# Down by seven products of quarters for the first 36 inner tiles, its weight sums on GpSimd

## The chip, the cores and the metric

The kernel runs on all 8 cores of one Trainium2 chip. The cores exchange nothing: each computes one half of the 2048 rows of one of the 4 batch entries, so 1024 rows a core. The metric is the device time of the slowest core in microseconds (us). Engines go by their short names: PE is TensorE, DVE is VectorE, ACT is ScalarE, POOL is GpSimd, SP is SyncE, which only issues DMAs here.

## The reference

```python
    x = L0_attn_Z_in                                   # (4, 2048, 2048)
    x = x + _layernorm(_L0_attn_ref(_layernorm(x, axis=-1), ...), axis=-1)
    x = x + _layernorm(_L0_ffn_ref(_layernorm(x, axis=-1), ...), axis=-1)

    def _L0_ffn_ref(x, gate_w, up_w, down_w, gate_s, up_s, down_s):
        xf = x.reshape(b * s, h)                       # h = 2048
        g = jnp.einsum('th,ih->ti', xf, gate_w) * gate_s   # i = 5632
        u = jnp.einsum('th,ih->ti', xf, up_w) * up_s
        hdn = jax.nn.silu(g) * u
        out = jnp.einsum('ti,hi->th', hdn, down_w) * down_s
```

The attention layer in front of the MLP is the same in both kernels and is not shown.

## The kernel before

The inner dimension of 5632 is cut into 44 inner tiles of 128. Gate and up are computed in pairs of inner tiles: number m = 2p is the gate weights of pair p, m = 2p + 1 its up weights, 44 numbers in all. A number is a 256 x 2048 weight matrix, seen as 2 x 2 quarters A11, A12, A21, A22 (each 128 rows of the output, 1024 of the hidden dimension); the normed input, `bop`, is seen as 2 x 2 quarters B11 to B22. Instead of eight products of quarters the kernel makes seven, numbered as in the table `PROD`: product 1 is A11 B11, product 2 A12 B21, product 3 S4 B22, product 4 A22 T4, product 5 S1 T1, product 6 S2 T2 and product 7 S3 T3. S1 to S4 are sums of weight quarters (`combos`, DVE, 128x1024 bf16), T1 to T4 sums of input quarters, made once. A product is 8 matmuls of 128x512 (`product`). Results are put together from three PSUM banks: ACT copies an intermediate result out (`copied`), DVE joins another one to it (`joined_up`), and from there the gate half goes through SiLU on ACT (`silu`) and the up half is multiplied on DVE with the scale and SiLU's result into `hdn` (`gated`). The numbers m = 0 and 1 are computed plainly, ahead of the loop.

Down multiplies `hdn` (the stationary side, 128 inner x 128 rows) with down's weights (moving, 128 x 512 columns). `BLKS` cuts the 44 inner tiles into nine blocks of 4 and one of 8. `down(b, tt)` computes row tile tt of block b in four PSUM banks, 4 x 4 matmuls, and DVE adds the four banks to the f32 sum `acc` in one instruction of 128x2048 (`acc_add`). The eight `down` calls of a block stand between the gate/up products of the next block, by the table `n_d` in the main loop. The last block is computed behind the loop, with the final norm and the store between its row tiles.

All orders are written out by hand. Each engine runs its own list in order (class `Prog`), and an instruction may wait for tokens of other engines; whatever stands behind a waiting instruction on its engine waits too. The weights are f32 in memory and are cast to bf16 by DMAs that POOL issues: one DMA for the four quarters of a number (`load_w`, 3 slots of `wr`, issued when product 3 of the number three before is done) and one for each inner tile of down (`load_dw`, 6 slots of `dwb`). POOL does nothing else in the loop. SP loads the inputs, spills and stores.

## Time and profile before

| | |
|---|---|
| time, median of 3 runs | 1045.38 us (1044.9 to 1103.56) |
| span of the profiled execution, slowest core | 1045.2 us |
| spans of the 8 cores | 1040.1 to 1045.2 us |
| PE busy | 1010.1 us, 97% |
| DVE busy | 595.1 us, 57% |
| ACT busy | 289.1 us, 28% |
| POOL busy | 52.8 us, 5% |
| granted TensorE clock, mean of core 0 | 0.992 |

The span runs from the first to the last instruction of the profiled execution. An engine's busy time is the union of its instructions' durations; instructions that only wait, branch or signal do not count. The durations of matmuls overlap, since a matmul starts before the one ahead of it has ended, so the distance between starts is what one costs. The attention layer takes the first 185 us, the loop over gate, up and down lasts until about 979 us, the rest is the last block of down with the final norm.

### The profile page before, as it was taken

The numbers are of one execution on the slowest core, as the hardware profiler recorded it, in microseconds if no ns is written. First come the engines' busy times: TensorE is split into PE (matmuls) and PEld (weight loads), VectorE is DVE, ScalarE is ACT, GpSimd is POOL, SyncE is SP. The second block draws the span as 40 slices with busy tenths as digits, with TensorE's granted clock in tenths as the row PEclk, the third lists the DMA queues.
The fourth block names the chain that finished last, engine by engine and source line by source line (L and its number), as shares of the span: only waits on it lengthen the run. The fifth ranks groups of instructions, "written<-read, shape, count | busy, mean of one in ns | idle before, by whom it ended". The sixth has DMA issues, their size and how long they took to land.

```text
span 1045.2 us, 13051 instructions; the slowest of 8 cores (1040.1 to 1045.2 us)
## 1 busy us (share of the span) xinstructions
PE 1010.1 (97%) x4893; PEld 464.7 (44%) x4893; DVE 595.1 (57%) x863; ACT 289.1 (28%) x421; POOL 52.8 (5%) x99
## 2 busy tenths in 40 slices
...
PEclk9999999999999999999999999999999999999997
...
GB/s 230 117 1 121 135 108 81 136 119 134 56 41 108 94 41 119 83 41 135 67 41 154 48 45 157 41 60 142 41 72 129 41 82 120 56 65 161 123 142 180
DMA packets 18349, 101.09 MB, mean 97 GB/s; under 512 B 2160, under 2 KB 2288, under 8 KB 9456
## 3 DMA queue, kind: packets, MB, share of 16 engines
...
q8 instruction: 40, 0.66, 0.3%
q14 instruction: 21, 0.17, 0.1%
...
## 4 chain that ended last, share of the span: by engine, by line
PE 79%; DMA 8%; DVE 5%; ACT 5%; issue 3%; POOL 0%; DVEq 0%; ACTq 0%; POOLq 0%
PE ps L822 43%; PE ps L861 24%; DMA dwb<-dw 6%; PE ps L455 6%; PE ps L755 3%; PE ps L424 3%; ACT junk L1010 1%; DVE acc L849 1%; DVE acc L1003 1%; DVE xr L520 1%; DMA bcb<-bc 1%; ACT lc L480 1%; PE ps L373 1%; ACT lc L557 0%; ACT pc L345 0%
## 5 line engine op out<-in xcount | busy, mean ns | idle before, releaser
L822 PE MATMUL ps<-bop,wr 128*128 128x512 bf16 x2352 | 519.9, 379 | 0.0
L822 PEld LDWEIGHTS ps<-bop,wr 128*128 128x128 bf16 x2352 | 230.0, 98 | 277.4 <-issue 0.3
L861 PE MATMUL ps<-dwb,hdn 128*128 128x512 bf16 x1344 | 307.4, 379 | 2.0 <-DMA dwb<-dw 2.0
L876 DVE TENSOR_TENSOR acc<-acc,ps 128x2048 f32<-128x2048 f32 x65 | 148.7, 2288 | 206.0 <-PE ps L861 206.0
L861 PEld LDWEIGHTS ps<-dwb,hdn 128*128 128x128 bf16 x1344 | 131.2, 98 | 161.7 <-issue 4.7
L795 ACT COPY tmp<-ps 128x512 f32<-128x512 f32 x126 | 73.3, 582 | 349.1 <-PE ps L822 349.1
L803 DVE TENSOR_TENSOR tmp<-tmp,ps 128x512 f32<-128x512 f32 x126 | 86.5, 686 | 92.9 <-ACT tmp L795 46.4
L455 PE MATMUL ps<-att,xT 128*128 128x512 bf16 x512 | 118.0, 379 | 0.4 <-DVE xT L352 0.3
L782 DVE TENSOR_TENSOR wr<-wr 128x1024 bf16<-128x1024 bf16 x168 | 114.2, 686 | 4.9 <-DMA wr<-gu 0.4
L733 ACT ACTIVATE sg<-tmp,cpks 128x512 bf16<-128x512 f32 x63 | 45.5, 722 | 237.1 <-DVE tmp L803 237.1
L455 PEld LDWEIGHTS ps<-att,xT 128*128 128x128 bf16 x512 | 49.2, 98 | 57.3 <-issue 1.3
L86 POOL DMA_DIRECT2D wr<-gu x44 | 23.4, 532 | 891.2 <-PE ps L822 623.2
L744 DVE SCALAR_TENSOR_TENSOR hdn<-tmp,cpks,sg 128x512 bf16<-128x512 f32 x63 | 47.3, 751 | 6.9 <-DVE tmp L803 0.5
L424 PE MATMUL ps<-V,Xn 128*128 128x512 bf16 x128 | 32.7, 379 | 1.4 <-ACT V L351 1.3
L874 DVE COPY acc<-ps 128x2048 f32<-128x2048 f32 x8 | 18.3, 2291 | 25.4 <-PE ps L861 25.4
L733 ACT ACTIVATE sg<-ps,cpks 128x512 bf16<-128x512 f32 x25 | 17.1, 687 | 50.6 <-PE ps L822 46.9
L744 DVE SCALAR_TENSOR_TENSOR hdn<-ps,cpks,sg 128x512 bf16<-128x512 f32 x25 | 18.6, 748 | 21.8 <-PE ps L822 11.0
L755 PE MATMUL ps<-bop,wr 128*128 128x512 bf16 x128 | 28.1, 379 | 0.0
L438 DVE TENSOR_SCALAR att<-ps 128x1024 bf16<-128x1024 f32 x15 | 18.3, 1222 | 14.1 <-PE ps L424 13.2
L1003 DVE SCALAR_TENSOR_TENSOR acc<-acc,dsB 128x512 f32<-128x512 f32 (+1 forms) x29 | 21.7, 747 | 3.1 <-DVE acc L876 0.2
L467 DVE SCALAR_TENSOR_TENSOR vp<-ps,sS,xr 128x512 f32<-128x512 f32 x32 | 22.9, 746 | 0.2 <-PE ps L455 0.2
...
## 6 DMA issues: line engine op xcount, KB each, us to landing
wr<-gu POOLq DMA_DIRECT2D x44, 1024.0 KB, 10.1
...
xr<-x SPq DMA_DIRECT2D x8, 1024.0 KB, 6.3
y<-xr SPq DMA_DIRECT2D x8, 1024.0 KB, 3.9
y<-acc POOLq DMA_DIRECT2D x6, 1024.0 KB, 8.3
...
x1r<-y SPq DMA_DIRECT2D x2, 1024.0 KB, 6.6
dsB<-dsr SPq DMA_DIRECT2D x1, 1024.0 KB, 13.0
```

The lines of the kernel that those rows point to most:

```text
L86: return self.put(eng, lambda e: e.dma_start(out, in_), after, sem, 16)
L424: t = pg.pe(lambda e, jt=jt: e.matmul(ps[:, bk, :], Xn[:, jt, nt * P:(nt + 1) * P], V[:, jt, q * MQ:(q + 1) * MQ], start=(jt == 0), stop=( ...
L455: t = pg.pe(lambda e: e.matmul(ps[:, bk, :], xT[:, i % 3, nt, :], att[:, nt, q * MQ:(q + 1) * MQ], start=(nt == 0), stop=(nt == NT - 1)), ...
L733: sl_t[q] = pg.ac(lambda e: e.activation(sg[:, q, :], src, AF.Silu, scale=cpk[:, C_GS + gi:C_GS + gi + 1]), [*after, *sg_free[q]])
L744: t = pg.dv(lambda e: e.scalar_tensor_tensor(hdn[:, gi % HS, h * MQ:(h + 1) * MQ], src, cpk[:, C_US + gi:C_US + gi + 1], sg[:, q, :], ALU. ...
L755: t = pg.pe(lambda e, ht=ht: e.matmul(ps[:, bk, :], wr[:, m, gi * 2 + ht // 8, (ht % 8) * P:(ht % 8 + 1) * P], bop[:, (B11, B21, B12, B22) ...
L782: cmb[(m, out)] = pg.dv(lambda e: e.tensor_tensor(u[:, out, :], u[:, in0, :], u[:, in1, :], op), [w_ld[m], *(cmb[(m, n)] for n in needs)])
L795: c = pg.ac(lambda e: e.copy(tmp[:, k, :], ps[:, bk, :]), [t, *tmp_free[k]])
L803: a = pg.dv(lambda e: e.tensor_tensor(tmp[:, k, :], tmp[:, k, :], ps[:, bk, :], ALU.add), [t, c])
L822: t = pg.pe(lambda e, c=c: e.matmul(ps[:, bk, :], wr[:, m % WS, ws, c * P:(c + 1) * P], bop[:, bs, c, :], start=(k in (1, 2, 5) and c == 0 ...
L861: t = pg.pe(lambda e, gi=gi, li=li, hc=hc: e.matmul(ps[:, banks[hc], :], hdn[:, gi % HS, tt * P:(tt + 1) * P], dw_at(gi)[:, hc * MQ:(hc + ...
L876: acc_t[tt] = pg.dv(lambda e: e.tensor_tensor(dst, dst, src, ALU.add), [t, acc_t[tt]])
```

## The change

For the first 36 inner tiles (18 pairs, 6 blocks of 3 pairs) down too is made of seven products of quarters. In a pair, `hdn` has quarters by inner tile and by half of the rows, down's weights by inner tile and by 512 columns; a weight unit u is a pair's weights for one half hp of the columns (`dwu`, four quarters loaded and three more for sums, T3 in place of B12; 5 slots). A down product (`d_product`) is 3 matmuls, one for each pair of the block. A block has 8 groups g (column half hp = g // 4, row tile tt = g % 4) of seven products in the order 1, 5, 6, 2, 7, 3, 4. Products 1, 6, 7 and 4 are accumulated one on top of the other in one bank, and so are 5 and 3, and after every product the bank is added to its place in `acc` (`plus`, DVE, 128x512); where the place is still empty, in block 0, ACT copies it instead. The sums of `hdn` (`h_sum`, 128x512 bf16, 4 a pair) are DVE's, the sums of down's weights (`u_sum`, 128x512 bf16, 4 a unit) are POOL's, the only arithmetic that POOL does.

The loop is laid out in slots: a slot is one gate/up product (order 6, 5, 7, 1, 4, 2, 3; products 1 and 2 belong to the next m), and a block of down goes with 42 slots, six numbers m. `DSLOT` puts two down products into slots 2 to 15 and 22 to 35, none into the others. The tables at the end say in which slots the units are fetched (`fetch`), their sums made, and the sums of `hdn` made. A unit can be fetched only when the half block that used its slot is through (`set_done`).

To make room, `wr` holds only quarters in use: S1 has a buffer of its own (`q4`), S2, S3 and S4 are written over A11, A21 and A12, and from m = 5 on a quarter is loaded by itself as soon as its place is free (`load_wq`): A11 behind product 6 and S4 of the number two before, A21 behind its product 7, A12 behind its product 3, A22 behind product 4 of the number three before. The last 8 inner tiles are computed as before, from weights in `dwl`.

```diff
-BLKS = [4] * 9 + [8]
-BASE = [sum(BLKS[:b]) for b in range(len(BLKS))]
-NB = len(BLKS)
...
+SB, NPB = 6, 3
+NPR = IT // 2
+FIRST_L = SB * NPB
+NL = IT - 2 * FIRST_L
+RS, US = 5, 5
+GRP = DT
+DORD = (1, 5, 6, 2, 7, 3, 4)
+SLOTS = 42
+DSLOT = [(0, 2)[2 <= s < 16 or 22 <= s < 36] for s in range(SLOTS)]
...
+    def gp(self, fn, after=()):
+        return self.put("gpsimd", fn, after, "GP")
...
+    def load_wq(m, q, after):
+
+        s = m % 3 if q == A22 else m % 2
+        w_ld[(m, q)] = pg.dma("gpsimd", f"w{s}{q}", w_q(m, q),
+                              t_gu.ap()[m][:, q, :], after)
+
+    def load_u(u, after=()):
+        u_ld[u] = pg.dma("gpsimd", f"u{u % US}", dwu[:, u % US, 0:4, :],
+                         t_du.ap()[u], after)
...
+    def combo_s1(m):
+        combo(m, S1, A21, A22, ALU.add, w_ld[(m, A21)], w_ld[(m, A22)],
+              pt.get((m - 1, 5)))
+
+    def combo_s3(m):
+        combo(m, S3, A11, A21, ALU.subtract, w_ld[(m, A11)], cmb[(m, S1)])
+
+    def combo_s2(m):
+        combo(m, S2, S1, A11, ALU.subtract, cmb[(m, S3)], pt[(m, 1)])
+
+    def combo_s4(m):
+        combo(m, S4, A12, S2, ALU.subtract, w_ld[(m, A12)], cmb[(m, S2)],
+              pt[(m, 2)])
...
+    def u_sum(u, out, in0, in1):
+        s = u % US
+        ut[(u, out)] = pg.gp(lambda e: e.tensor_tensor(
+            dwu[:, s, out, :], dwu[:, s, in0, :], dwu[:, s, in1, :],
+            ALU.subtract),
+            [u_ld[u], *(ut[(u, a)] for a in (T1, T2) if (u, a) in ut)])
+
+    def u_sums(u):
+        return [lambda: u_sum(u, T1, B12, B11), lambda: u_sum(u, T2, B22, T1),
+                lambda: u_sum(u, T4, B21, T2), lambda: u_sum(u, T3, B22, B12)]
+
+    def plus(bk, tt, k, t, first):
+
+        ks = slice(k * MQ, (k + 1) * MQ)
+        if first:
+            a = pg.ac(lambda e: e.copy(acc[:, tt, ks], ps[:, bk, :]), [t])
+        else:
+            a = pg.dv(lambda e: e.tensor_tensor(
+                acc[:, tt, ks], acc[:, tt, ks], ps[:, bk, :], ALU.add),
+                [t, acc_t[(tt, k)]])
+        acc_t[(tt, k)] = a
+        tok_bank[bk] = (a,)
...
+    def d_product(b, g, k):
+
+        hp, tt = g // 4, g % 4
+        bk = {2: 2, 5: 1, 3: 1}.get(k, (0, 3)[g % 2])
+        ws, bs = PROD[k]
+        for n, j in enumerate(range(NPB)):
+            u = (2 * b + hp) * NPB + j
+            need = [hs_t[(b, j, ws)] if ws in (S1, S2, S3, S4)
+                    else hd[(NPB * b + j, ws)],
+                    ut[(u, bs)] if bs in (T1, T2, T3, T4) else u_ld[u]]
+            if n == 0:
+                need += tok_bank[bk]
+            t = pg.pe(lambda e, j=j, u=u, n=n: e.matmul(
+                ps[:, bk, :], h_in(b, j, ws)[:, tt * P:(tt + 1) * P],
+                dwu[:, u % US, bs, :], start=(k in (1, 2, 5) and n == 0),
+                stop=(n == NPB - 1), skip_group_check=(k not in (1, 2))),
+                need, sig=(n == NPB - 1))
+        dlast[(b, k)] = t
+        if g % 4 == 3 and k == DORD[-1]:
+            set_done[2 * b + hp] = t
+        plus(bk, *{1: (tt, hp), 2: (tt, hp), 5: (4 + tt, hp + 2),
+                   7: (4 + tt, hp + 2), 6: (tt, hp + 2), 3: (tt, hp + 2),
+                   4: (4 + tt, hp)}[k], t, b == 0 and k in (1, 5, 6, 4))
...
-    def down(b, tt):
-        nb = BLKS[b]
-        t = down_mm(b, tt, (0, 1, 2, 3),
-                    [(li, hc) for li in range(nb) for hc in range(4)], never)
-        if tt == DT - 1:
-            for li in range(nb):
-                hd_last[BASE[b] + li] = t
-        acc_add(b, tt, (0, 1, 2, 3), t)
...
+    def fetch(u):
+        if not 0 <= u < 2 * FIRST_L:
+            return
+        if u >= US:
+            load_u(u, [set_done[(u - US) // NPB]])
+        else:
+            load_u(u, [x for i in xr_gone[u] for x in (spill[i], lnf_done[i])])
+
+    for b in range(-1, SB):
+        o = SLOTS * (b + 1)
+        for n, (g, k) in enumerate((g, k) for g in range(GRP) for k in DORD):
+            if b >= 0:
+                dq.setdefault(o + D_AT[n], []).append((b, g, k))
+        u0 = 6 * b + 5
+        for s, u in ((15, u0), (17, u0 + 1), (23, u0 + 2),
+                     (35, u0 + 3), (39, u0 + 4), (43, u0 + 5)):
+            at(o + s, lambda u=u: fetch(u))
+        for n, slots in enumerate((
+                (21, 21, 22, 23), (24, 25, 28, 29), (31, 32, 33, 35),
+                (42, 43, 44, 45), (45, 46, 49, 50), (52, 53, 56, 57))):
+            u = u0 + n
+            if 0 <= u < 2 * FIRST_L:
+                for f, s in zip(u_sums(u), slots):
+                    at(o + s, f)
+        if b + 1 < SB:
+            for j, slots in ((0, (36, 36, 37, 38)), (1, (38, 38, 40, 40)),
+                             (2, (42, 42, 43, 43))):
+                for f, s in zip(h_sums(b + 1, j), slots):
+                    at(o + s, f)
...
-        b = next(k for k in range(NB) if 2 * (m // 2) < BASE[k] + BLKS[k])
-        n = m - BASE[b]
-        cs = combos(m + 1) if m + 1 < NM else [lambda: None] * 4
-        n_d = (0, 3, 3, 2)[n] if 0 < b and n < 4 else 0
-        done = (0, 0, 3, 6, 8)[min(n, 4)]
-        product(m, 6)
-        cs[0]()
-        product(m, 5)
-        cs[1]()
-        if n_d:
-            down(b - 1, done)
-        product(m, 7)
-        cs[2]()
-        if m + 1 < NM:
-            product(m + 1, 1)
-            if n_d == 3:
-                down(b - 1, done + 1)
-            product(m, 4)
-            cs[3]()
-            product(m + 1, 2)
-            if n_d:
-                down(b - 1, done + n_d - 1)
-            product(m, 3)
-            if m + 3 < NM:
-                load_w(m + 3, [w_free[m]])
...
+        o = 7 * (m - 2 * NPB) + SLOTS
+        more = m + 1 < NM
+        for s, k in enumerate((6, 5, 7, 1, 4, 2, 3)):
+            if not more and s > 2:
+                break
+            product(m + 1 if k in (1, 2) else m, k)
+            for d in dq.get(o + s, ()):
+                d_product(*d)
+            if s == 0 and m > 2:
+                combo_s4(m)
+            if more and s in (1, 3, 4):
+                {1: combo_s1, 3: combo_s3, 4: combo_s2}[s](m + 1)
+            ahead = m + 3 if k == 4 else m + 2
+            if 3 <= m and ahead < NM and k in LOADED:
+                load_wq(ahead, LOADED[k],
+                        [pt[(m, k)], *([cmb[(m, S4)]] if k == 6 else ())])
+            for f in side.get(o + s, ()):
+                f()
```

On PE, a stretch of the loop before (L822 is a gate/up product's matmuls, 8 each; L861 is down's).

```order
L822 MATMUL ps<-bop,wr 128x512 x24
L861 MATMUL ps<-dwb,hdn 128x512 x16
L822 MATMUL ps<-bop,wr 128x512 x32
L861 MATMUL ps<-dwb,hdn 128x512 x16
L822 MATMUL ps<-bop,wr 128x512 x80
L861 MATMUL ps<-dwb,hdn 128x512 x16
```

And PE in the change, from the last slot of a block's first half (slot 15) over six slots without down to slots 22 to 24 (L871 gate/up, L959 down; hS holds sums of hdn).

```order
L959 MATMUL ps<-dwu,hS 128x512 x3
L959 MATMUL ps<-dwu,hdn 128x512 x3
L871 MATMUL ps<-bop,wr 128x512 x16
L871 MATMUL ps<-bop,q 128x512 x8
L871 MATMUL ps<-bop,wr 128x512 x24
L871 MATMUL ps<-bop,q 128x512 x8
L959 MATMUL ps<-dwu,hdn 128x512 x3
L959 MATMUL ps<-dwu,hS 128x512 x3
L871 MATMUL ps<-bop,wr 128x512 x8
L959 MATMUL ps<-dwu,hS 128x512 x3
L959 MATMUL ps<-dwu,hdn 128x512 x3
L871 MATMUL ps<-bop,wr 128x512 x8
```

Down comes in threes of matmuls for each bank instead of sixteens for four banks.

On DVE before, one number m of an up half with three calls of `down` (L876 the add of four banks, L803 a join, L744 a gating, L782 a sum of weight quarters).

```order
L782 TENSOR_TENSOR wr<-wr 128x1024 [waits w1]
L782 TENSOR_TENSOR wr<-wr 128x1024 [waits DV]
L876 TENSOR_TENSOR acc<-acc,ps 128x2048 [waits PE]
L803 TENSOR_TENSOR tmp<-tmp,ps 128x512 [waits AC]
L744 SCALAR_TENSOR_TENSOR hdn<-tmp,cpks,sg 128x512 [waits DV]
L782 TENSOR_TENSOR wr<-wr 128x1024
L744 SCALAR_TENSOR_TENSOR hdn<-ps,cpks,sg 128x512 [waits PE]
```

In the change, slots 20 to 24 of a block (L851 join, L785 gating, L822 weight sum, L939 the add of one bank).

```order
L851 TENSOR_TENSOR tmp<-tmp,ps 128x512 [waits PE]
L822 TENSOR_TENSOR wr<-wr 128x1024 [waits w11]
L939 TENSOR_TENSOR acc<-acc,ps 128x512 [waits PE] x2
L822 TENSOR_TENSOR q<-wr 128x1024 [waits w02,w13]
L851 TENSOR_TENSOR tmp<-tmp,ps 128x512 [waits AC]
L785 SCALAR_TENSOR_TENSOR hdn<-tmp,cpks,sg 128x512 [waits DV]
L939 TENSOR_TENSOR acc<-acc,ps 128x512 [waits PE] x3
L939 TENSOR_TENSOR acc<-acc,ps 128x512 [waits PE,DV]
L822 TENSOR_TENSOR wr<-wr 128x1024 [waits w00]
```

The adds of `acc` now stand in every slot with down, behind the join and the gating of that slot, and the weight sums wait for single quarters (w02: the quarter A21 of an even m).

On POOL before, the loop is nothing but loads.

```order
L86 DMA wr<-gu 128x4096 [waits PE] x4
L86 DMA dwb<-dw 128x2048 x4
L86 DMA wr<-gu 128x4096 [waits PE] x4
L86 DMA dwb<-dw 128x2048 x4
L86 DMA wr<-gu 128x4096 [waits PE] x4
```

In the change, from slot 15 (the fetch of u = 6b + 5) to slot 25 of a block (L924 is a sum of down's weights).

```order
L91 DMA dwu<-du 128x2048 [waits PE]
L91 DMA wr<-gu 128x1024 [waits PE]
L91 DMA dwu<-du 128x2048
L91 DMA q<-gu 128x1024 [waits PE]
L91 DMA wr<-gu 128x1024 [waits PE]
L91 DMA wr<-gu 128x1024 [waits PE,DV]
L924 TENSOR_TENSOR dwu<-dwu 128x512 [waits u0]
L924 TENSOR_TENSOR dwu<-dwu 128x512 [waits GP] x2
L91 DMA wr<-gu 128x1024 [waits PE]
L91 DMA dwu<-du 128x2048
L924 TENSOR_TENSOR dwu<-dwu 128x512
L924 TENSOR_TENSOR dwu<-dwu 128x512 [waits u1]
```

Loads of quarters and units now stand in one list with subtractions, and a subtraction that waits for its unit holds the loads behind it.

## Rows read from the trace of the kernel before

**Rows 1.** Cores: span and mean granted clock of each.

```profile
core 0: 1045.2 us, clock 0.992
...
core 3: 1040.1 us, clock 0.995
```

**Rows 2.** The page, parts 1 and 2: busy time, and granted clock by slice.

```profile
PE 1010.1 (97%) x4893; PEld 464.7 (44%) x4893; DVE 595.1 (57%) x863; ACT 289.1 (28%) x421; POOL 52.8 (5%) x99
...
PEclk9999999999999999999999999999999999999997
```

**Rows 3.** Busy time by stretch, core 0: stretch, length, then each engine's busy time.

```profile
218.00:970.00 752.00, 749.99 (x3473) 339.17 (x3472) 412.08 (x442) 128.49 (x207) 42.47 (x80) 1.00 0.51 86
```

**Rows 4.** Timeline of PE, merged: start, length, engine, line, operation, count.

```profile
469.67 17.21 PE L822 MATMUL ps<-bop,wr 128*128 128x512 bf16 x79
486.72 3.62 PE L861 MATMUL ps<-dwb,hdn 128*128 128x512 bf16 x16
490.18 3.62 PE L822 MATMUL ps<-bop,wr 128*128 128x512 bf16 x16
```

**Rows 5.** Groups by line and shape, whole span: count | busy, mean ns | idle before.

```profile
L876 DVE TENSOR_TENSOR acc<-acc,ps 128x2048 f32<-128x2048 f32 x65 | 148.7, 2288 | 206.0 <-PE ps L861 206.0
...
L782 DVE TENSOR_TENSOR wr<-wr 128x1024 bf16<-128x1024 bf16 x168 | 114.2, 686 | 4.9 <-DMA wr<-gu 0.4
L803 DVE TENSOR_TENSOR tmp<-tmp,ps 128x512 f32<-128x512 f32 x126 | 86.5, 686 | 92.9 <-ACT tmp L795 46.4 <-PE ps L822 45.1
L795 ACT COPY tmp<-ps 128x512 f32<-128x512 f32 x126 | 73.3, 582 | 349.1 <-PE ps L822 349.1
...
L744 DVE SCALAR_TENSOR_TENSOR hdn<-tmp,cpks,sg 128x512 bf16<-128x512 f32 x63 | 47.3, 751 | 6.9 <-DVE tmp L803 0.5
...
L849 DVE TENSOR_TENSOR acc<-acc,ps 128x512 f32<-128x512 f32 x28 | 19.2, 684 | 0.0
```

**Rows 6.** Timeline of all engines from 512 us: product 7, ACT's copy, DVE's join.

```profile
512.62 3.62 PE L822 MATMUL ps<-bop,wr 128*128 128x512 bf16 x16
...
514.66 0.59 ACT L795 COPY tmp<-ps 128x512 f32<-128x512 f32 x1 [6.38 <-PE ps L822]
515.35 0.69 DVE L803 TENSOR_TENSOR tmp<-tmp,ps 128x512 f32<-128x512 f32 x1 [0.17 <-ACT tmp L795]
```

**Rows 7.** Timeline of DVE at 499 and 557 us: a gating's neighbours.

```profile
499.56 0.74 DVE L744 SCALAR_TENSOR_TENSOR hdn<-ps,cpks,sg 128x512 bf16<-128x512 f32 x1
500.22 0.68 DVE L782 TENSOR_TENSOR wr<-wr 128x1024 bf16<-128x1024 bf16 x1
...
557.86 0.69 DVE L803 TENSOR_TENSOR tmp<-tmp,ps 128x512 f32<-128x512 f32 x1 [2.63 <-PE ps L822]
558.65 0.75 DVE L744 SCALAR_TENSOR_TENSOR hdn<-tmp,cpks,sg 128x512 bf16<-128x512 f32 x1
```

**Rows 8.** DMA issues at 506 us and at 483 us: KB written, us to landing.

```profile
wr<-gu POOLq DMA_DIRECT2D x1, 1024.0 KB, 8.9
...
wr<-gu POOLq DMA_DIRECT2D x1, 1024.0 KB, 17.4
```

**Rows 9.** Timeline of POOL from 471 us: the issues of loads.

```profile
471.89 0.53 POOL L86 DMA_DIRECT2D wr<-gu  x1 [18.46 <-PE ps L822]
472.41 2.13 POOL L86 DMA_DIRECT2D dwb<-dw  x4
483.98 0.54 POOL L86 DMA_DIRECT2D wr<-gu  x1 [9.44 <-PE ps L822]
```

More of the change, by code:

```diff
@@ L725, in build_nc, with raw, raw_free @@
         square1(i, 1)
-    sl_t, hd_t, hd_gi, hd_last = {}, {}, {}, {}
+    sl_t, hd, hs_t, ut, dlast = {}, {}, {}, {}, {}
     sg_free = {q: tuple(pc_free) for q in range(4)}
     acc_t = {}
+    def raw(p, q):
+        s = p % RS
+        return hdn[:, s, q, :] if s < RS - 1 else hdn4[:, q, :]
+    USED_BY = {A11: 1, A12: 2, A21: 7, A22: 4}
+    def raw_free(p, q):
+        if p >= RS:
+            return [dlast[((p - RS) // NPB, USED_BY[q])]]
+        if p == RS - 1:
+            return [pt[(2, 3)]]
+        return [x1_tok[6 + p // 2]]
     def silu(gi, q, src, after):
@@ L774, in build_nc, with w_in, combo @@
     cmb, st, tmp_free, tmp_n = {}, {}, {}, [0]
[L776 to L789 removed]
+    W_AT = {S2: A11, S3: A21, S4: A12}
+    def w_in(m, a):
+        return q4[:, :] if a == S1 else w_q(m, W_AT.get(a, a))
+    def combo(m, out, in0, in1, op, *after):
+        cmb[(m, out)] = pg.dv(lambda e: e.tensor_tensor(
+            w_in(m, out), w_in(m, in0), w_in(m, in1), op), after)
+    def combo_s1(m):
[8 more added lines that the diff above has]
+              pt[(m, 2)])
     def copied(m, name, bk, t):
@@ L843, in product, with h_in, h_sum @@
             w_free[m] = t
+    HS_AT = {S1: 0, S2: 1, S4: 2}
+    def h_in(b, j, a):
+        if a in HS_AT:
+            return hS[:, j, HS_AT[a], :]
+        return raw(NPB * b + j, A21 if a == S3 else a)
+    def h_sum(b, j, out, in0, in1, op, k):
+        p = NPB * b + j
+        free = ([dlast[(b - 1, k)]] if b else
+                [pt[(2, 3)], spill[4], lnf_done[4]])
+        t = [hs_t[(b, j, a)] if a in (S1, S2) else hd[(p, a)]
+             for a in (in0, in1)]
+        w = [hs_t[(b, j, S1)]] if out == S3 else free
+        hs_t[(b, j, out)] = pg.dv(lambda e: e.tensor_tensor(
+            h_in(b, j, out), h_in(b, j, in0), h_in(b, j, in1), op),
+            [*t, *w])
```

179 lines of the change are left out of this document (88 added, 91 removed).

## The prediction

> **What bounds the kernel now.** First the cores: all eight lie between 1040.1 and 1045.2 us at a granted clock of 0.99, so the slowest one, core 0, speaks for all [rows 1]. Its page says PE 97% busy, DVE 57%, ACT 28%, POOL 5% [rows 2]. Busy shares are averages, so next the table by stretch: in the 752 us of the MLP's loop PE is busy for 749.99 us at full clock, DVE for 412 us and POOL for 42 us [rows 3]. Whatever leaves PE's list in this loop therefore leaves the time, as long as nothing else comes in its way. A row of busy PE does not tell what one matmul costs, since matmuls overlap; the starts do: 79 matmuls from 469.67 to 486.72 us are 0.216 us each, and 16 down matmuls to 490.18 also 0.216 us, with no loss where the loop goes from gate/up to down and back [rows 4]. The profiled execution has a span of 1045.2 us; the median of the runs shown is 1045.38, so I make the sum against the span and put the 0.2 us around it on top.
>
> **What is removed: matmuls.** Down's first 36 inner tiles took 36 x 8 x 4 = 1152 matmuls of 128x512. Now there are 6 blocks x 8 groups x 7 products x 3 pairs = 1008 of the same shape. The last 8 tiles (256 matmuls), gate and up, and everything before and behind the loop keep their count. 144 x 0.216 = 31.1 us less: 1045.2 - 31.1 = 1014.1 us of span, 1014.3 us of time. That is the floor; the rest of this part is about what is lost above it. 2% of 1045.4 (about what a measurement of this kernel can tell from no change) is 1024.5, so 10.2 us of new PE idle time decide between faster and within 2%.
>
> **What is added on DVE.** A slot of the new loop is one gate/up product (8 x 0.216 = 1.73 us of PE); in 28 of a block's 42 slots two down products (6 x 0.216) make it 3.02 us. A block is 28 x 3.02 + 14 x 1.73 = 108.8 us; the same six tiles took 528 x 0.216 = 114.0. DVE's large adds, 8 per four tiles at 2.288 us [rows 5], go: 72 x 2.288 = 165 us. For them come 336 adds of 128x512 at 0.684 (the tail's L849 is the same operation), of which 32 in block 0 are ACT copies at 0.582 (18.6 us, ACT is at 28%): 304 x 0.684 = 208 us. The 72 sums of hdn have no row: half a 128x1024 sum, 0.34 us, to the f32 row of 512 elements, 0.69; I take 0.42, between them, nearer to the bf16 row: 30 us. So a block costs DVE 56 x 0.684 + 24 x 0.686 (weight sums) + 18 x 0.686 (joins) + 12 x 0.751 (gating) + 12 x 0.42 = 81 us of 108.8, 75%. It fits, but not everywhere alike: a slot with a gating, a join or weight sum, and two adds (products 7, 4 and 3 of an odd m, product 2 issued a tile ahead in an even one) is 2.8 of 3.02 us; 8 of the 28 are such.
>
> There latency decides. A down product may enter its bank only when the add has read the one before, and the plan leaves 1.73 us plus at most one down product for it. Tightest is product 7 of an odd m, where the join waits for ACT's copy. Counted from the slot's first matmul: last matmul ends 7 x 0.216 + 0.379 = 1.89; ACT's copy starts 0.15 us behind that (512.62 + 1.89 = 514.51, copy at 514.66), the join 0.69 us later [rows 6]; gating starts 0.79 behind a join, and the next DVE instruction 0.66 behind gating [rows 7]. So the first add starts at 1.89 + 0.15 + 0.69 + 0.79 + 0.66 = 4.18 and ends at 4.86, while PE would like to go on at 3.02 + 1.73 = 4.75. That is 0.1 us late, 0.2 with a signal's way, in the two such slots of each block but the first: 11 x 0.2 = 2 us. Behind products 2 and 3 the copy is older and the join starts at 1.99: gating 2.78, adds 3.44 and some 4.1, ended at 4.75, wanted at 3.02 + 1.73 + 0.65 = 5.40, a margin of 0.65 us; where ACT's SiLU stands in for the gating, it is more.
>
> **What is added on POOL.** 144 subtractions of 128x512 bf16, and DMA issues: whole-tile weight loads become quarters, 205 loads against 88, 117 more at 0.53 us each [rows 9] = 62 us on an engine that is 5% busy. No row shows a POOL subtraction. Lower bound: half of DVE's 128x1024 bf16 sum, 0.34 us; upper bound: DVE's 2.288 us for four times the elements in f32. I take 0.69, DVE's time for 512 f32 elements at one a cycle, as the nearest in shape. POOL then works some 100 us more, far from full at either end. What counts is where a sum is urgent. Of each block one quarter (tile u = 6b+5) comes late: its load can start only when the first half of the block's down is through (slot 15) and T1 is wanted in slot 22. From the start of slot 21: product 6 ends at 1.89, the load issue ahead of T1 ends at 2.5, T1 is wanted by the third matmul of the second down product at 1.73 + 1.73 + 0.65 + 0.43 = 4.54. So T1 may take 2.0 us. T3 stands behind two loads issued in slot 23 (start at 1.89 + 0.1 + 2 x 0.53 = 3.05 of that slot) and is wanted at 3.02 + 1.73 + 0.43 = 5.18: 2.1 us. At 0.34 and 0.69 nothing is late; at 2.29 about 0.5 us a block, 3 us in all.
>
> No run shows DVE and POOL computing together either. If nothing collides, the price is 0. If a POOL subtraction holds up a DVE instruction with two SBUF operands (weight sums, gating, sums of hdn; not the adds from PSUM) until it ends, the tight slots suffer: in slot 23 T3 begins at 3.05 and gating wants to begin at 3.52, so gating slips by the subtraction's time less 0.47; in slot 9 a T1 begins at 2.52, and gating slips by its time less 1.0. At 0.34 that is nothing, at 0.69 it is 0.2 us a block, 1.2 us in all, at 2.29 it is 3.1 us a block, and the 0.65 us elsewhere is overrun too, by about as much again: 6 us a block, 33 us in all. I take 1.2 us.
>
> Two pages of the Trainium skill speak against the change at this place. "SBUF — State Buffer", § Who interferes with whom, says that a DVE instruction with two SBUF inputs and a GpSimd instruction that reads SBUF block each other for the whole instruction; that is the collision just priced, and no run here shows it. "GPSIMD Engine Reference", § 3.1, counts about 2.6 cycles an element at 1.2 GHz for a two-input operation; 512 elements would be an estimated 1.1 us, the collisions 0.7 us a block or 4 us in all, and the sum 1020 instead of 1018.
>
> **What is moved: the loads.** A weight tile was loaded whole, three tiles ahead, and one such load (1024 KB written) lands 8.9 us after its issue when alone, 17.4 us behind another and four of down's [rows 8]. Those six issues carry 4096 KB from 471.89 to 483.98 + 17.4 = 501.4 us: 7.2 us per 1024 KB when queued [rows 8, 9]. Now a quarter (256 KB) has as little as 6 slots: A21 is wanted by the weight sum S1, and without down products 6 slots are 10.4 us. The worst stretch, slots 35 to 43, issues 256 x 5 + 512 x 3 = 2816 KB, 19.8 us of transfers in 8 x 1.73 = 13.8 us, so the queue runs 6 us behind at its end; the A21 load in it (slot 37) has 768 KB ahead of it, all issued before it, and is through about 7.2 us after the first of them. Whole block: 9216 KB, 65 us of 108.8. The last eight tiles need 17 us from slot 293 for a queue of 2304 KB, 16 us, and the first wanted land first. The loads' new waits are for PE's products, which POOL follows anyway, and for DVE's sum S4 (the A11 quarter): behind that one wait stand the subtractions of the same slot, and in slot 35 the load of the next u tile. Hidden, price 0. If the cover were gone: an S1 held up by its DMA holds every add queued behind it on DVE, and those hold PE.
>
> **Sum.** 1014.3 + 2 (tight slots) + 1.2 (collisions) = 1017.5, rounded 1018 us. The bounds of the unknown prices alone run from 1014 to 1014.3 + 2 + 3 + 33 = 1052.
>
> **Rivals.**
> (A) Forecast: PE stays the bound, under 10 us lost: 1014 to 1024. For it: DVE at 75%, margins of some tenths nearly everywhere. Chance 0.57.
> (B) DVE becomes the bound where it gates: POOL subtractions near the upper bound, colliding, 1.9 to 5 us a block: 1025 to 1045. For it: 2.8 of 3.02 us; against: only 8 of 28 slots are that full, and the others let DVE catch up. Chance 0.26.
> (C) The loads come late, the one that ends on the other side. POOL issues in order, and a weight quarter stands behind subtractions which wait for a transfer themselves. If a quarter landed like a queued tile (17.4 us) two A21 loads a block would be 17.4 - 10.4 = 7 us late: 12 x 7 = 84 us, 1098. It decides from a landing of 13.0 us: 12 x 2.6 = 31 us is the whole gain. Against: 7.2 us per 1024 KB and only 768 KB ahead. Chance 0.08 beyond 1066 (2% slower), 0.06 in a light form, 1025 to 1065.
> (D) The change doesn't do what it says: three matmuls to a product are too short, and each of 336 products loses 0.09 us to its waits, 31 us, so 1045. Against: PE changes lines every 16 matmuls without loss [rows 4]. Chance 0.03.
>
> **Numbers.** Faster by over 2%: A, 0.57. Within 2%: B, light C and D, 0.35. Slower: 0.08. The time is A's, 1018. Range: A whole and three quarters of B (its light end), 1013 to 1040; what lies above it is the end of B with D (0.09) and C (0.11). A's own range is 1014 to 1024.
>
> **What would show it.** Right: 1264 down matmuls, still 0.216 us apart; the loop some 28 us shorter; PE idle for less than 10 us more, before down products released by DVE's acc; POOL subtractions under 1.2 us; gating still 0.75 us. For B: gating and weight sums longer than 0.75 and 0.69, PE idle behind DVE wherever a gating stands ahead of the adds. For C: DVE's weight sums waiting for a DMA, or POOL subtractions waiting for u loads with PE idle behind them. Wrong above all if POOL needs over 2 us a subtraction.

## The result, and the profile after

The changed kernel takes **1068.1 us** (median of four runs, 1067.0 to 1069.4) where the kernel before takes 1045.1 beside it: a ratio of **1.0217, 95% interval 1.0201 to 1.0232**. It is slower by 2.2%; forecast were 1018 us and a range that ended at 1040. In some executions the cores of one die show a lower granted clock and take longer; they are left out of the medians and ratios here, except that one of the two executions under the ratio of experiment 8 has two such cores.

The cores of the profiled execution first: the slowest answers to core 0 in [rows 1], with nearly the same clock on all eight (0.976 to 0.981), but no longer 0.99.

```profile
core 5: 1066.3 us, clock 0.976
```

The page of the changed kernel, parts 1 and 2, answers to [rows 2]: 144 matmuls fewer (4893 to 4749), and yet the span is 21.1 us longer. POOL went from 52.8 to 286.7 us.

```profile
span 1066.3 us, 14359 instructions; the slowest of 8 cores (1058.4 to 1066.3 us)
...
PE 997.7 (94%) x4749; PEld 453.2 (43%) x4749; DVE 732.1 (69%) x1167; ACT 308.3 (29%) x453; POOL 286.7 (27%) x360
```

The same table by stretch as [rows 3], over the MLP's loop of the changed kernel (stretch, length, busy time of PE, PEld, DVE, ACT and POOL, granted clock, DMA share, GB/s). Before, PE was idle for 2 of 752 us; now for 37 of 774.

```profile
218.00:992.00 774.00, 736.65 (x3327) 327.61 (x3326) 548.58 (x746) 147.84 (x239) 278.31 (x345) 0.98 0.59 86
```

What PE waits for, from the view of waits of the changed kernel (waiting line, what released it: us in all, times, longest):

```profile
PE ps L959 <- DVE acc L939: 30.3, 15, 4.1
...
PE ps L959 <- ACT acc L937: 3.6, 2, 3.4
PE ps L871 <- DMA wr<-gu: 3.3, 1, 3.3
```

So down's products stand behind DVE's adds. Why are the adds late? The groups by line and shape of the changed kernel, in the columns of [rows 5]:

```profile
L939 DVE TENSOR_TENSOR acc<-acc,ps 128x512 f32<-128x512 f32 x304 | 200.5, 684 | 110.4 <-PE ps L959 97.1 <-ACT tmp L843 7.9 <-ACT sg L777 2.4
...
L785 DVE SCALAR_TENSOR_TENSOR hdn<-tmp,cpks,sg 128x512 bf16<-128x512 f32 x63 | 64.3, 1021 | 6.6
...
L912 DVE TENSOR_TENSOR hdn<-hdn 128x512 bf16<-128x512 bf16 x18 | 24.2, 1343 | 0.0
L822 DVE TENSOR_TENSOR q<-wr,q 128x1024 bf16<-128x1024 bf16 x13 | 23.0, 1773 | 2.3 <-PE ps L871 2.3
...
L924 POOL TENSOR_TENSOR dwu<-dwu 128x512 bf16<-128x512 bf16 x144 | 169.6, 1190 | 5.3 <-DMA dwu<-du 1.1
```

The adds themselves (L939) take 684 ns, as priced. The gating (L785), 751 ns before, has a mean of 1021; a sum of hdn (L912), priced at 420, has 1343; one kind of weight sum (L822, the 13 that write and read `q`), 686 before, has 1773. A POOL subtraction takes 1.19 us. The smallest, the median and the largest of one line, in ns, show which instructions are held up:

```profile
L785 DVE SCALAR_TENSOR_TENSOR hdn<-tmp,cpks,sg x63: 750/751/3158, 228.6 to 1001.5; 128x512 bf16<-128x512 f32 x63
...
L912 DVE TENSOR_TENSOR hdn<-hdn x18: 411/418/3975, 262.3 to 860.5; 128x512 bf16<-128x512 bf16 x18
L924 POOL TENSOR_TENSOR dwu<-dwu x144: 1139/1164/1680, 236.2 to 922.0; 128x512 bf16<-128x512 bf16 x144
```

In both of DVE's lines the median is as short as ever and the longest take 3 to 4 us; POOL's hardly vary. The costliest place of a block, on the timeline of the changed kernel (start, length, engine, line, operation, count; idle time ahead):

```profile
498.05 1.89 PE L871 MATMUL ps<-bop,wr 128*128 128x512 bf16 x8
...
499.77 0.81 PE L959 MATMUL ps<-dwu,hdn 128*128 128x512 bf16 x3
...
500.42 0.81 PE L959 MATMUL ps<-dwu,hS 128*128 128x512 bf16 x3
...
501.07 1.89 PE L871 MATMUL ps<-bop,wr 128*128 128x512 bf16 x8
...
501.71 3.98 DVE L912 TENSOR_TENSOR hdn<-hdn 128x512 bf16<-128x512 bf16 x1
502.03 3.36 POOL L924 TENSOR_TENSOR dwu<-dwu 128x512 bf16<-128x512 bf16 x3
...
505.61 0.67 DVE L851 TENSOR_TENSOR tmp<-tmp,ps 128x512 f32<-128x512 f32 x1
...
506.21 1.27 DVE L939 TENSOR_TENSOR acc<-acc,ps 128x512 f32<-128x512 f32 x2
...
507.03 1.44 PE L959 MATMUL ps<-dwu,hS 128*128 128x512 bf16 x3 [4.07 <-DVE acc L939]
```

The first four rows answer to [rows 4]: from 498.05 to 501.07 a slot with two down products takes exactly the 3.02 us of the plan. Then a sum of hdn, 0.42 us of work, lies on DVE from 501.71 to 505.69. POOL's three subtractions lie from 502.03 to 505.39; DVE is through 0.30 us behind the last of them. Join and adds stand behind it in DVE's order, and PE waits 4.07 us for a bank.

The other place, which is the tight slot 23 of the prediction, the rows 60 us earlier in the same view (neighbours as in [rows 6, 7]):

```profile
440.60 1.89 PE L871 MATMUL ps<-bop,wr 128*128 128x512 bf16 x8
...
443.32 0.69 DVE L851 TENSOR_TENSOR tmp<-tmp,ps 128x512 f32<-128x512 f32 x1 [1.17 <-ACT tmp L843]
...
444.12 3.16 DVE L785 SCALAR_TENSOR_TENSOR hdn<-tmp,cpks,sg 128x512 bf16<-128x512 f32 x1
444.44 2.27 POOL L924 TENSOR_TENSOR dwu<-dwu 128x512 bf16<-128x512 bf16 x2
447.20 1.27 DVE L939 TENSOR_TENSOR acc<-acc,ps 128x512 f32<-128x512 f32 x2
...
448.02 0.81 PE L959 MATMUL ps<-dwu,hdn 128*128 128x512 bf16 x3 [2.51 <-DVE acc L939]
```

The slot's first matmul starts at 440.60. The gating starts 3.52 us behind it (0.80 behind the join), as foreseen, and lasts until both subtractions are over, although its row begins 0.32 us ahead of them. And an idle PE costs more than the idle time. Behind the 4.07 us, by microsecond (columns as above):

```profile
507.00:508.00 1.00, 0.97 (x3) 0.43 (x4) 0.48 (x1) 0.57 (x2) 0.00 (x0) 0.50 0.72 141
508.00:509.00 1.00, 1.00 (x4) 0.29 (x2) 0.43 (x1) 0.00 (x0) 0.00 (x0) 0.50 0.52 102
509.00:510.00 1.00, 1.00 (x4) 0.33 (x3) 0.26 (x1) 0.00 (x0) 0.00 (x0) 0.50 0.41 76
510.00:511.00 1.00, 1.00 (x6) 0.42 (x5) 0.73 (x2) 0.00 (x0) 0.00 (x0) 0.86 0.18 37
511.00:512.00 1.00, 1.00 (x6) 0.48 (x5) 0.56 (x1) 0.11 (x1) 0.00 (x0) 1.00 0.00 0
```

The granted clock is 0.50 (1.2 GHz) for 3 us and a part of the fourth, (1 - 0.86)/0.5 = 0.3 us, and then 1.00 again: 3.3 us at half speed, which loses half of that, 1.65 us. An idle time of this length isn't always followed by such a stretch: on core 1 of the same execution PE was idle for 2.50 us until 449.0 us, at the same place, and the clock stayed at 1.00. The balance is that of the slowest core.

**Balance.** Span 1066.3 less the floor 1014.1 is 52.2 us. PE's three waits above make 37.2 of it. The idle times of 2.51 and 4.07 us come in four of the six blocks each, and one of 3.4 us and one of 3.3 us besides: ten, each followed by a stretch at half clock. Ten times 1.65 is 16.5 us; the balance leaves 15.0 for it and everything else. In a regular block: 2.51 + 4.07 + 0.59 (a third, small wait) + 2 x 1.65 = 10.5 us on 108.8 of plan, 119.3; in the trace the product at 448.02 us comes again at 567.71, 119.7 later.

### The profile page after: what moved, and what is told of

It reads as the page before. It is cut to its first block, busy times and chain, and to the rows that moved or that the text cites. A ratio compares the mean times of both kernels' runs of the same rounds, so it can differ in the third digit from the quotient of the medians.

```text
span 1066.3 us, 14359 instructions; the slowest of 8 cores (1058.4 to 1066.3 us)
## 1 busy us (share of the span) xinstructions
PE 997.7 (94%) x4749; PEld 453.2 (43%) x4749; DVE 732.1 (69%) x1167; ACT 308.3 (29%) x453; POOL 286.7 (27%) x360
## 4 chain that ended last, share of the span: by engine, by line
PE 77%; DVE 9%; issue 5%; ACT 5%; DMA 3%; DVEq 0%; SPq 0%; ACTq 0%; POOLq 0%
PE ps L871 44%; PE ps L959 20%; PE ps L466 5%; PE ps L435 3%; PE ps L795 3%; DMA wr<-gu 3%; DVE hdn L912 2%; ACT junk L1142 1%; DVE acc L975 1%; DVE tmp L851 1%; DVE acc L1135 1%; DMA xr<-xtop 1%; DVE xr L531 1%; DVE acc L939 1%; ACT lc L491 1%
## 5 line engine op out<-in xcount | busy, mean ns | idle before, releaser
L871 PE MATMUL ps<-bop,wr 128*128 128x512 bf16 x1864 | 438.1, 383 | 3.3 <-DMA wr<-gu 3.3
L871 PEld LDWEIGHTS ps<-bop,wr 128*128 128x128 bf16 x1864 | 184.5, 99 | 231.2 <-issue 17.4
L939 DVE TENSOR_TENSOR acc<-acc,ps 128x512 f32<-128x512 f32 x304 | 200.5, 684 | 110.4 <-PE ps L959 97.1
L91 POOL DMA_DIRECT2D wr<-gu x147 | 81.3, 553 | 500.6 <-PE ps L871 392.1
L924 POOL TENSOR_TENSOR dwu<-dwu 128x512 bf16<-128x512 bf16 x144 | 169.6, 1190 | 5.3 <-DMA dwu<-du 1.1
L959 PE MATMUL ps<-dwu,hdn 128*128 128x512 bf16 x576 | 151.5, 386 | 11.0 <-DVE acc L939 10.7
L851 DVE TENSOR_TENSOR tmp<-tmp,ps 128x512 f32<-128x512 f32 x126 | 86.3, 685 | 83.5 <-PE ps L871 57.4
L959 PE MATMUL ps<-dwu,hS 128*128 128x512 bf16 x432 | 119.1, 395 | 23.1 <-DVE acc L939 19.6
L871 PE MATMUL ps<-bop,q 128*128 128x512 bf16 x440 | 103.9, 379 | 0.0
L959 PEld LDWEIGHTS ps<-dwu,hdn 128*128 128x128 bf16 x576 | 56.5, 99 | 82.7 <-issue 17.9
L959 PEld LDWEIGHTS ps<-dwu,hS 128*128 128x128 bf16 x432 | 42.4, 100 | 79.0 <-issue 32.9
L785 DVE SCALAR_TENSOR_TENSOR hdn<-tmp,cpks,sg 128x512 bf16<-128x512 f32 x63 | 64.3, 1021 | 6.6
L871 PEld LDWEIGHTS ps<-bop,q 128*128 128x128 bf16 x440 | 43.0, 98 | 51.9
L822 DVE TENSOR_TENSOR wr<-wr 128x1024 bf16<-128x1024 bf16 x82 | 56.7, 692 | 0.0
L987 PE MATMUL ps<-dwl,hdn 128*128 128x512 bf16 x256 | 55.6, 379 | 0.0
L822 DVE TENSOR_TENSOR q<-wr 128x1024 bf16<-128x1024 bf16 x28 | 35.5, 1268 | 12.6 <-PE ps L871 11.3
```

The source lines that it names most:

```text
L91: return self.put(eng, lambda e: e.dma_start(out, in_), after, sem, 16)
L785: t = pg.dv(lambda e: e.scalar_tensor_tensor(raw(p, r), src, cpk[:, C_US + gi:C_US + gi + 1], sg[:, q, :], ALU.mult, ALU.mult), [*after, s ...
L822: cmb[(m, out)] = pg.dv(lambda e: e.tensor_tensor(w_in(m, out), w_in(m, in0), w_in(m, in1), op), after)
L851: a = pg.dv(lambda e: e.tensor_tensor(tmp[:, k, :], tmp[:, k, :], ps[:, bk, :], ALU.add), [t, c])
L871: t = pg.pe(lambda e, c=c: e.matmul(ps[:, bk, :], w_in(m, ws)[:, c * P:(c + 1) * P], bop[:, bs, c, :], start=(k in (1, 2, 5) and c == 0), ...
L924: ut[(u, out)] = pg.gp(lambda e: e.tensor_tensor(dwu[:, s, out, :], dwu[:, s, in0, :], dwu[:, s, in1, :], ALU.subtract), [u_ld[u], *(ut[(u ...
```

## The experiments

The edits are against the changed kernel unless said otherwise. The first five tell whether the subtractions are to blame at all, and by what.

**1. Without subtractions.** Down's products read loaded quarters in their place.

```diff
-                     ut[(u, bs)] if bs in (T1, T2, T3, T4) else u_ld[u]]
+                     u_ld[u]]
...
-                dwu[:, u % US, bs, :], ...
+                dwu[:, u % US, {T1: B12, T2: B22, T4: B21}.get(bs, bs), :], ...
...
-                for f, s in zip(u_sums(u), slots):
-                    at(o + s, f)
+                pass
```

> The changed kernel without POOL's 144 subtractions; the down products that would use T1 to T4 read loaded quarters instead, so down's sums are left out of the computation. All else stays: 1008 down matmuls, 336 adds, quarter loads. Theory L (POOL's subtractions shut DVE's instructions with two SBUF operands out, a run of subtractions until its end, and PE pays the idle time and then some 3 us at half clock): the 2.5, 4.1 and 0.6 us of PE idle time in each block go, gating is back at 0.75 us, time 1016 to 1022. Rival F (DVE's list is too full with the 336 adds, POOL or not): 1055 or more, PE still waits for DVE's acc. Rival Q (quarter loads come late): 1050 or more, with weight sums waiting for a DMA.

Measured: 1019.2 us, ratio 0.9754 (0.9739 to 0.9769), span 1017.3. No gating above 753 ns, and PE's waits of the loop are these:

```profile
PE ps L871 <- DMA wr<-gu: 1.5, 1, 1.5
...
PE ps L959 <- DVE acc L939: 0.4, 1, 0.4
PE ps L959 <- ACT acc L937: 0.2, 1, 0.2
```

All but 3.2 us of the 52 us above the floor hang on the subtractions. Products of three matmuls, DVE's load, and the loads of quarters cost next to nothing; the rivals that lay the loss there fall.

**2. The same subtractions on DVE.** Full computation, one word changed.

```diff
-        ut[(u, out)] = pg.gp(lambda e: e.tensor_tensor(
+        ut[(u, out)] = pg.dv(lambda e: e.tensor_tensor(
```

> The same 144 subtractions in the same slots, made by DVE instead of POOL, 60 us more for DVE at 0.42 us each (it then has some 81 + 10 of a block's 109 us). Theory L: no collision is left, gating 0.75 us, time 1016 to 1030. Rival F: DVE's list is fuller still, so slower than the change, 1075 or more.

Measured: 1020.6 us, ratio 0.9759 (0.9741 to 0.9776). The group and PE's largest waits of the loop:

```profile
L924 DVE TENSOR_TENSOR dwu<-dwu 128x512 bf16<-128x512 bf16 x144 | 59.8, 419 | 0.8 <-DMA dwu<-du 0.2
```

```profile
PE ps L959 <- DVE dwu L924: 1.7, 5, 0.3
PE ps L871 <- DMA wr<-gu: 1.2, 1, 1.2
PE ps L959 <- DVE acc L939: 0.7, 2, 0.4
```

On the "full" engine a subtraction takes 0.42 us against 1.19, and no instruction of DVE is longer than it should be. So it isn't too much work that slows the changed kernel. This version beats both kernels: 2.4% below the one before, 4.5% below the changed one (0.9759/1.0217).

**3. Subtractions held back to the end of the slot's gating.** Each waits in addition for DVE's count after the slot's product, so it can't start ahead of the gating.

```diff
+    pace = [0]
...
-            [u_ld[u], *(ut[(u, a)] for a in (T1, T2) if (u, a) in ut)])
+            [u_ld[u], *(ut[(u, a)] for a in (T1, T2) if (u, a) in ut),
+             ("DV", pace[0])])
...
+            pace[0] = pg.count["DV"]
```

> POOL keeps its subtractions, but each one also waits for what DVE had before it in its slot up to join and gating, so that they run while DVE adds from PSUM, and no long run of subtractions forms at the end of a stretch without down. Theory L: the idle times of 4.1 and 2.5 us in a block fall below 1 us each and with them the half clock; up to 1 us a block may come back as PE waiting for a late T1 or T3; 1020 to 1045. If a single subtraction costs what it costs wherever it stands, or rival F: 1060 to 1075.

Measured: 1026.6 us, ratio 0.9817 (0.9801 to 0.9832).

```profile
L785 DVE SCALAR_TENSOR_TENSOR hdn<-tmp,cpks,sg x63: 750/750/753, 229.7 to 960.4; 128x512 bf16<-128x512 f32 x63
...
L912 DVE TENSOR_TENSOR hdn<-hdn x18: 409/416/1370, 263.1 to 825.3; 128x512 bf16<-128x512 bf16 x18
```

The gating is never held now, and PE's waits for the adds fall from 30.3 to 3.0 us, with the same 144 subtractions on POOL. Weight sums are still held (the group `q<-wr,q` keeps its mean of 1775 ns): here a held instruction that has no adds close behind it costs little.

**4. The same place only written.** The subtractions become memsets of their result (which is then not the difference).

```diff
-        ut[(u, out)] = pg.gp(lambda e: e.tensor_tensor(
-            dwu[:, s, out, :], dwu[:, s, in0, :], dwu[:, s, in1, :],
-            ALU.subtract),
+        ut[(u, out)] = pg.gp(lambda e: e.memset(
+            dwu[:, s, out, :], 0.0),
```

> Each of POOL's 144 subtractions is replaced by a memset of the same 128x512 place, so that POOL writes SBUF at the same points of its list but reads nothing; down's weight sums are zero, so part of down is left out. If it is POOL's reading that collides with DVE's second SBUF operand: gating at 0.75 us and 1016 to 1025, as without subtractions. If any POOL work in SBUF shuts DVE out: gating over 0.85 us and idle times in proportion to the memset's length, 1030 to 1065.

Measured: 1020.5 us, ratio 0.9764 (0.9743 to 0.9785). On its timeline memsets overlap DVE instructions with two SBUF operands, which keep their length:

```profile
488.28 0.69 DVE L822 TENSOR_TENSOR q<-wr 128x1024 bf16<-128x1024 bf16 x1 [0.44 <-PE ps L871]
488.35 0.55 POOL L924 MEMSET dwu<- 128x512 bf16 x1
...
489.23 0.42 DVE L912 TENSOR_TENSOR hdn<-hdn 128x512 bf16<-128x512 bf16 x1
489.33 0.55 POOL L924 MEMSET dwu<- 128x512 bf16 x1
```

No instruction of DVE is longer than it should be in the whole loop, so POOL being busy, or writing, holds nobody up. Left are its reads, or its longer time.

**5. A read of one operand.** Copies of the first operand in place of the subtractions.

```diff
-        ut[(u, out)] = pg.gp(lambda e: e.tensor_tensor(
-            dwu[:, s, out, :], dwu[:, s, in0, :], dwu[:, s, in1, :],
-            ALU.subtract),
+        ut[(u, out)] = pg.gp(lambda e: e.tensor_copy(
+            dwu[:, s, out, :], dwu[:, s, in0, :]),
```

> Each of POOL's 144 subtractions is replaced by a copy of its first operand, 128x512 bf16, so POOL reads one operand instead of two; down's weight sums are left out. If reading is what collides: gating and sums on DVE are held up again, by the copy's length (0.5 to 0.8 us, the memset's was 0.54), 1021 to 1045. If it were the length of POOL's runs alone, and reading or not made no difference, a copy as short as the memset would give the memset's 1020 us and gating of 0.75 us throughout.

Measured: 1022.2 us, ratio 0.9771 (0.9753 to 0.9788): by its time not to be told from the memsets, but by its rows. A copy (median 0.62 us against 0.54 for a memset) stretches DVE's instructions again:

```profile
L785 DVE SCALAR_TENSOR_TENSOR hdn<-tmp,cpks,sg x63: 750/751/1165, 227.7 to 957.0; 128x512 bf16<-128x512 f32 x63
...
L912 DVE TENSOR_TENSOR hS<-hdn,hS x18: 417/419/1762, 260.2 to 818.8; 128x512 bf16<-128x512 bf16 x18
```

It is the reading that collides. The longest sum of hdn was held for 1.76 - 0.42 = 1.34 us, until two copies in a row (0.62 us each) were over: again a run, not one instruction.

**6. Four in one slot.** If DVE stays out until a run of subtractions ends, longer runs must cost more. All four of a unit are put into one slot.

```diff
-                (21, 21, 22, 23), (24, 25, 28, 29), (31, 32, 33, 35),
-                (42, 43, 44, 45), (45, 46, 49, 50), (52, 53, 56, 57))):
+                (21, 21, 21, 21), (25, 25, 25, 25), (32, 32, 32, 32),
+                (43, 43, 43, 43), (46, 46, 46, 46), (53, 53, 53, 53))):
```

> The changed kernel with the four subtractions of a unit all in one slot (21, 25, 32, 43, 46, 53), so the same 144 in 36 runs of four, 4.7 us each. Theory L with runs (DVE waits until a run ends): DVE instructions of up to 5 us, 1 to 3 us of PE idle time at each run that meets a gating or a weight sum, with half clock behind the longer ones: 1085 to 1130. If POOL and DVE took turns instruction by instruction, the order would not matter: 1060 to 1075.

Measured: 1031.1 and 1031.4 us, two times only, so there is no interval. The expectation of 1085 and more was wrong: it is faster than the changed kernel.

```profile
474.33 5.59 POOL L924 TENSOR_TENSOR dwu<-dwu 128x512 bf16<-128x512 bf16 x4
475.25 0.80 DVE L822 TENSOR_TENSOR wr<-q,wr 128x1024 bf16<-128x1024 bf16 x1
...
477.23 1.68 DVE L785 SCALAR_TENSOR_TENSOR hdn<-tmp,cpks,sg 128x512 bf16<-128x512 f32 x1
```

The last of the four subtractions by itself, from the same view of POOL alone:

```profile
478.32 1.60 POOL L924 TENSOR_TENSOR dwu<-dwu 128x512 bf16<-128x512 bf16 x1
```

POOL is at it for 5.59 us without a pause that the view shows, and DVE gets a weight sum and a gating through inside. "Until the end of the run" is wrong as it stood. But 5.59 us for four is 1.40 each, not 1.16: inside a unit T2 and T4 wait for POOL's own results, and the weight sum comes in at T2's wait. In the changed kernel T3 of one unit and T1 of the next stand side by side without one. Two experiments test this new form. It doesn't cover everything here: the gating comes in between T4 and T3, where POOL has nothing to wait for. T3 starts 1.11 us behind T4 as in any run, and it is T3 that is stretched, to 1.60 us. All such places of this kernel follow directly on a stop of POOL, here the wait of T4.

**7. A wait on POOL's own count ahead of each subtraction.** Slots and order stay; each subtraction waits for the one ahead of it, which POOL works off first anyway.

```diff
-            [u_ld[u], *(ut[(u, a)] for a in (T1, T2) if (u, a) in ut)])
+            [u_ld[u], *(ut[(u, a)] for a in (T1, T2) if (u, a) in ut),
+             ("GP", pg.count.get("GP", 0))])
```

> The changed kernel with one thing added: every POOL subtraction waits for the one before it to be finished (in the change only T2 and T4 wait for their own operand). Slots, order and number stay. Theory L2 (DVE is kept out as long as POOL has a next subtraction that need not wait; where POOL must wait for its own signal, DVE gets in between): DVE's longest gating falls from 3.16 to under 2.0 us, its longest sum of hdn from 3.98 to under 1.8, the 4.1 and 2.5 us of PE idle time in a block to under 1.5, the half clock behind them goes, 1025 to 1042. Rival P (what made the bunched kernel quicker was only where its subtractions stood): no change, 1060 to 1069.

Measured: 1042.9 us, ratio 0.9976 (0.9965 to 0.9986), just above what was expected, as are the longest gating (2.06 against 2.0 us) and the idle times (1.88 against 1.5). The place of the 3.98 us in the changed kernel now reads:

```profile
498.46 1.78 DVE L912 TENSOR_TENSOR hdn<-hdn 128x512 bf16<-128x512 bf16 x1
...
498.78 3.77 POOL L924 TENSOR_TENSOR dwu<-dwu 128x512 bf16<-128x512 bf16 x3
...
501.58 0.59 PE L960 MATMUL ps<-dwu,hS 128*128 128x512 bf16 x2 [1.88 <-DVE acc L940]
```

The three subtractions have become slower (3.77 us against 3.36), the sum of hdn ends behind the first of them, and PE's wait falls from 4.07 to 1.88 us. One wait that delays nothing of POOL's input buys 25 us; the rival by which only the place of the subtractions counts falls. It comes in two parts: PE's waits of the loop fall from 37.2 to 25.3 us (18.5 + 3.5 + 2.4 + 0.9), and the half clock is nearly gone (clock 0.991 to 0.994 on all cores), since the idle times of 1.88 us aren't followed by it.

**8. Eight subtractions without a wait to stop at.** Two units' subtractions are interleaved (T1, T1, T2, T2, ...), so that each finds the result it needs ready.

```diff
-                (21, 21, 22, 23), (24, 25, 28, 29), (31, 32, 33, 35),
-                (42, 43, 44, 45), (45, 46, 49, 50), (52, 53, 56, 57))):
+                (21,), (32,), (32,), (43,), (53,), (53,))):
...
-                for f, s in zip(u_sums(u), slots):
-                    at(o + s, f)
+                if n in (1, 4) and u + 1 < 2 * FIRST_L:
+                    both = zip(u_sums(u), u_sums(u + 1))
+                    at(o + slots[0], *(f for fs in both for f in fs))
...
```

> Subtractions bunched as in the bunched kernel, but those of two units that are both loaded are interleaved in slots 32 and 53 (T1, T1, T2, T2, T4, T4, T3, T3), so that each one's operand is two instructions old and POOL never has to stop: runs of eight, 9.4 us. Theory L2: DVE instructions of up to 9 us behind such a run, PE idle for 4 to 7 us with half clock behind it, twice a block: 1090 to 1150. Rival P, or turns instruction by instruction: DVE instructions of no more than 2.1 us as in the bunched kernel, 1025 to 1040.

Measured: 1122.6 us in the quickest execution, ratio 1.0811 (1.071 to 1.0912).

```profile
516.72 8.92 POOL L924 TENSOR_TENSOR dwu<-dwu 128x512 bf16<-128x512 bf16 x8
517.64 8.55 DVE L822 TENSOR_TENSOR wr<-q,wr 128x1024 bf16<-128x1024 bf16 x1
...
528.99 1.44 PE L959 MATMUL ps<-dwu,hdn 128*128 128x512 bf16 x3 [6.67 <-DVE acc L939]
```

A weight sum of 0.69 us takes 8.55; it ends at 526.19, and POOL's run at 525.64. These rows are of core 4; on core 1, of the other die, the longest weight sum takes 8.59 us as well. The 144 subtractions are the same as in the changed kernel, and so is DVE's work; what differs is where POOL stops, and the slots. By the time alone the slots could be the reason; against it speak the row, which lasts as long as the run of eight, and experiment 7, which left the slots alone.

**9. The loads, apart.** Experiment 2 with three loads of down's last tiles moved from slot 16 to slot 22, past the weight quarter for which PE waits 1.2 us there.

```diff
-    for s, j, n in ((16, 2, 2), (16, 3, 2), (16, 4, 2), (36, 0, 1),
+    for s, j, n in ((22, 2, 2), (22, 3, 2), (22, 4, 2), (36, 0, 1),
```

> The subtractions on DVE, as in the run before, and the first three loads of the last eight tiles' weights six slots later (slot 22 instead of 16 behind the last block), so that the weight quarters A22, A12 and A11 are no longer queued behind 1536 KB of them. If those loads are what PE's one wait of 1.2 us for a weight quarter comes from, it goes, and the time is 1018 to 1020; if the quarter is late for another reason, 1020 to 1022 and the wait stays.

Measured: 1021.3 us, ratio 0.9759 (0.9744 to 0.9775), the same ratio as experiment 2. The wait for `wr<-gu` is gone from the trace, but no time that can be measured with it.

## Why the prediction was wrong, step by step

- **Removed matmuls: right.** 144 fewer, at the pace of 0.216 us; without subtractions the span is 1017.3 on a floor of 1014.1 (experiment 1).
- **DVE's work: right.** Adds 684 ns, sums of hdn 417 ns where nothing collides (priced 420), and DVE has room even for the 60 us of subtractions (experiment 2). The 2 us for the tight slots were too many: PE's waits for the adds are 0.4 us in experiment 1.
- **A subtraction's time: mis-sized.** 1.19 us against 0.69 taken, inside the bounds of 0.34 and 2.29. The Trainium skill's figure ("GPSIMD Engine Reference", § 3.1), an estimated 1.1 us here, was nearer. The deadlines of 2.0 and 2.1 us hold: PE has no wait for a POOL result in the changed kernel's list.
- **The price of a collision: the step that failed.** The prediction had the right partners (weight sums, gating and sums of hdn, not the adds from PSUM) but charged "the subtraction's time less 0.47", one subtraction to a collision, 1.2 us in all. At the measured 1.19 us its own formula gives 0.72 in slot 23 and 0.19 in slot 9, 5.5 us over six blocks and a sum of 1022. The order that it counted on wasn't there either: T3 began 3.84 us into slot 23 (444.44 - 440.60) and not 3.05, so behind the gating's 3.52, and the gating waited all the same. The trace shows three things in its place. A held instruction waits for a whole run of subtractions that have nothing to wait for: two in slot 23 (gating 3.16 us, where one would give 0.75 + 0.72), three from slots 44 and 45 (3.98 us), eight in experiment 8. A slot in the plan isn't a time: a subtraction without a wait runs as soon as POOL gets to it, so subtractions placed one or two slots behind the held instruction (for the gating the next unit's T1) lengthened these runs. And the dearest place was one that the prediction hadn't looked at: sums of hdn with join and adds behind them, 4.07 us in four of the six blocks.
- **Clock: not priced.** The sum counted waits at their length only; the stretches at 0.50 behind them make up to 15 of the 52 us.
- **Loads: nearly right.** Priced 0; one wait of 1.2 to 4.1 us for a weight quarter near the loop's end, in the changed kernel (3.3) and all experiments but the ninth. Landings in the changed kernel have medians of 4.4 us (143 quarters) and 9.3 us (the 13 quarters into `q`) for 256 KB and 9.5 for 512 KB, below the 13.0 at which rival C decided. A slip in its working cost nothing: 4096 KB in the 29.5 us of [rows 8, 9] are 7.4 us per 1024 KB, not 7.2.
- **Rivals.** B had the mechanism (DVE late where it gates, held by POOL) and the wrong size, as it rested on the same formula; even the upper bound of 33 us fell short of the 49 that experiment 1 puts on the subtractions. C, the only one on the slow side, wasn't it: the chance of 0.08 for slower belonged to B as well, since nothing in the rows of before bounded a collision from above. D fell with the slots of exactly 3.02 us.

**The mechanism, as far as shown.** A POOL instruction that reads SBUF shuts out DVE's instructions with two SBUF operands, with one operand read or two (experiments 4, 5), and not those from PSUM. DVE gets its turn where POOL stops to wait for a signal, be it POOL's own (experiments 6 to 8), where a load's issue stands between two subtractions, and in experiment 6 also at the passage from T4 to T3, directly behind a stop. Counted over all eight cores, a DVE instruction that stood waiting as one subtraction of the changed kernel ended stayed out in all 186 cases in which the next followed without a stop, and came in in all 40 with a wait that stopped POOL and in all 103 with a load's issue between them; in experiment 7, where every subtraction waits, it came in in all 199. On this the Trainium skill ("SBUF — State Buffer", § Who interferes with whom) names the same partners, and excepts a GpSimd instruction that only writes, as experiment 4 shows. The same page of the Trainium skill (§ SBUF: two separate sides) says that whoever of these two starts first has the shared ports for its whole instruction. There the measurement differs and decides: 8.55 us over eight instructions, and nearly always to DVE's cost, even where DVE's row begins 0.3 us ahead of POOL's. The delay travels because DVE works in order, and PE can't fill a bank that no add has read. **Open** is why the turn isn't given between two subtractions without a wait, and why it is given there directly behind a stop (experiment 6), and why an idle time of 2.5 us is followed by half clock on one core and not on another; the trace shows the ends of instructions, not who holds what.
